# A decoder layer on eight cores: eighteen projection pieces ahead of the attention cycles, GpSimd's work at other places, the last output projection by halves

## The edit

Two more pieces (both of V) are made ahead of the cycles: 18 instead of 16. The remaining 18 are dealt out anew, one K piece or two V pieces to each cycle; before, cycle 0 had two V pieces and cycle 9 two K pieces. GpSimd's memset of the ones in `v2[1]` moves from behind the query blocks to the start of the kernel, and its three casts run one after the other once the first norm is done. VectorE's subtraction for chunk 3 moves from cycle 0 to ahead of the cycles, those of chunks 4 and 5 one cycle forward. In the last output projection the reciprocal and the multiplication are done by halves (k = 0 and 1), and TensorE waits for each half.

```diff
-BEFORE = 16
-LATE = (2, 1, 1, 2, 2, 1, 1, 2, 2, 2, 2, 2)
+BEFORE = 18
+LATE = (1, 1, 2, 2, 1, 1, 2, 2, 1, 1, 2, 2)
...
-LOWS = {3: 0, 4: 3, 5: 7}
+LOWS = {4: 2, 5: 6}
...
             def out_project():
                 te.wait_ge(num_steps, 3)
-                te.wait_ge(o2_ready, 1)
                 for k in range(KD):
+                    te.wait_ge(o2_ready, k + 1)
                     mm = te.matmul(A[0][:, 0:D], o2T[:, k, :], wo2[:, k, :], start=False, stop=k == KD - 1)
...
             turn_rows()
-            pieces(14, 15)
+            pieces(14, 16)
             cross_queries()
-            pieces(15, BEFORE)
+            pieces(16, BEFORE)
...
             magnitudes(3)
-            take_pieces(14, 15)
+            take_pieces(14, 16)
...
-            take_pieces(15, BEFORE)
+            take_pieces(16, BEFORE)
...
-            ge.memset(v2[0][:, :, :, 1:3, :], 1.0).then_inc(set_den, 1)
+            for b in range(B):
+                ge.memset(v2[b][:, :, :, 1:3, :], 1.0).then_inc(set_den, 1)
...
-            late_high(3)
-            ge.wait_ge(qbd_ready[0], 2)
-            ge.memset(v2[1][:, :, :, 1:3, :], 1.0).then_inc(set_den, 1)
-            late_high(4)
-            late_high(5)
+            ge.wait_ge(y1_normed, 1)
+            for n in range(FIRST_LATE, CHUNKS):
+                late_high(n)
...
             queries()
+            split_low(3)
...
-            ve.reciprocal(rec[:, :, :], rec[:, :, :]).then_inc(den_steps, 1)
+            ve.reciprocal(rec[:, 0, :], rec[:, 0, :]).then_inc(den_steps, 1)
             ve.wait_ge(num_steps, 5)
             ve.tensor_tensor(num[:, :, :], num[:, :, :], num_high[:, :, :], ALU.add).then_inc(num_steps, 1)
             ve.wait_ge(den_steps, 8)
             ve.wait_ge(num_steps, 6)
-            ve.tensor_tensor(o2T[:, :, SLOT:SLOT + SEQ], num[:, :, :], rec[:, :, :], ALU.mult).then_inc(o2_ready, 1)
+            ve.tensor_tensor(o2T[:, 0, SLOT:SLOT + SEQ], num[:, 0, :], rec[:, 0, :], ALU.mult).then_inc(o2_ready, 1)
+            ve.reciprocal(rec[:, 1, :], rec[:, 1, :]).then_inc(den_steps, 1)
+            ve.wait_ge(den_steps, 9)
+            ve.tensor_tensor(o2T[:, 1, SLOT:SLOT + SEQ], num[:, 1, :], rec[:, 1, :], ALU.mult).then_inc(o2_ready, 1)
```

## The computation

```python
# x: (16, 56, 256), ctx_2048: (16, 1500, 256), 16 heads of 16
x = layernorm(x + self_attention(x))
q, k, v = x @ Wq.T + bq, ctx_2048 @ Wk.T + bk, ctx_2048 @ Wv.T + bv     # by heads
scores = clip(q @ k^T / 4, -50, 50); masked ones -50
probs = softmax(scores)
delta = clip(residual_scale, 0, 0.3) * ((probs @ v) @ Wo.T + bo)
x = layernorm(x + layernorm(delta, gamma, beta))
x = layernorm(x + ffn(x))
```

## The kernel as it stood

| | |
|---|---|
| time, median of 3 runs | 105.1 us (104.76 to 105.16) |
| profiled execution, its own time | 104.79 us |
| span of its slowest core | 103.0 us (cores 101.6 to 103.0) |
| TensorE matmul busy | 92.2 us, 90% |
| VectorE busy | 66.1 us, 64% |
| ScalarE busy | 56.5 us, 55% |
| GpSimd busy | 19.3 us, 19% |

### Its profile

How to read it: one execution, slowest core, us unless ns; L and a number is a source line. 1 busy time by engine, 2 the same in 40 slices (tenths; PEclk the granted TensorE clock), 3 DMA queues, 4 the chain that set the end, 5 groups by cost and what they waited for, 6 DMA issues and landing times.

```text
span 103.0 us, 3696 instructions; the slowest of 8 cores (101.6 to 103.0 us)
## 1 busy us (share of the span) xinstructions
PE 92.2 (90%) x1623; PEld 71.1 (69%) x1623; DVE 66.1 (64%) x152; ACT 56.5 (55%) x98; POOL 19.3 (19%) x25
## 2 busy tenths in 40 slices
PE   5999959999999987999999999999799898997900
PEld 2344938869888886687998779998499774434800
DVE  5104997847154209965688799987938554777661
ACT  5003545737387857786876788687556920007400
POOL 7522970020014198000000000000000000260020
PEclk9999999999999999999999999999999999999997
DMA  2789999999971000000000000000000000000001
GB/s 64 211 188 290 303 307 291 356 299 329 272 240 50 0 0 0 6 10 0 6 6 0 6 0 6 6 0 6 0 6 0 6 0 0 0 0 6 0 0 45
DMA packets 3023, 8.54 MB, mean 83 GB/s; under 512 B 463, under 2 KB 1215, under 8 KB 2752
## 3 DMA queue, kind: packets, MB, share of 16 engines
q1 hardware_dynamic: 2936, 8.25, 26.4%
q10 hardware_dynamic: 72, 0.06, 0.2%
HBM read 8.20 MB, written 0.11 MB: 81 GB/s over the span
## 4 chain that ended last, share of the span: by engine, by line
PE 72%; issue 11%; ACT 6%; DVE 5%; POOL 2%; POOLq 1%; DVEq 0%; ACTq 0%
PE SC L619 15%; PE SC L655 13%; PE SC L624 11%; PE A L678 10%; PE SC L702 7%; ACT P L850 3%; PE A L624 3%; PE A L619 3%; POOL small L969 2%; ACT kst L812 1%; PE SC L459 1%; PE SC L522 1%; PE SC L578 1%; PE A L696 1%; PE SC L531 1%
## 5 line engine op out<-in xcount | busy, mean ns | idle before, releaser
L850 ACT ACTIVATE P<-SC,mbias,mscale 125x896 f32<-125x896 f32 (+1 forms) x25 | 25.3, 1066 | 8.6 <-PE SC L655 8.6
L1158 DVE TENSOR_SCALAR P<-P 125x896 f32<-125x896 f32 (+1 forms) x25 | 16.3, 658 | 11.3 <-ACT P L850 11.1
L655 PE MATMUL SC<-qbd,kst 32*125 32x112 f32 x384 | 13.7, 279 | 1.7 <-ACT kst L812 0.8
L655 PEld LDWEIGHTS SC<-qbd,kst 32*125 32x125 f32 x384 | 11.6, 183 | 4.5 <-ACT P L850 1.6
L702 PE MATMUL SC<-warm_w 128*128 128x512 bf16 x46 | 13.2, 447 | 1.1 <-DVE warm_w L1038 1.1
L969 POOL TENSOR_TENSOR small<-small,neg_half 128x1 f32<-128x1 f32 x4 | 2.2, 553 | 55.2 <-DVE small L1219 47.5
L678 PE MATMUL A<-P,v 125*32 125x56 f32 x768 | 12.2, 214 | 0.3 <-ACT v L815 0.3
L678 PEld LDWEIGHTS A<-P,v 125*32 125x32 f32 x768 | 10.4, 110 | 1.6 <-issue 0.4
L702 PEld LDWEIGHTS SC<-warm_w 128*128 128x128 bf16 x46 | 5.0, 112 | 7.8 <-issue 3.3
L812 ACT ACTIVATE kst<-SC,consts_sb 128x500 f32<-128x500 f32 x10 | 6.8, 675 | 3.6 <-PE SC L619 3.5
L624 PE MATMUL SC<-wv_hi,chi 128*125 128x256 f32 x36 | 7.8, 307 | 0.0
(11 more groups left out here) (196 smaller groups left out, 150.0 us busy)
## 6 DMA issues: line engine op xcount, KB each, us to landing
craw<-in_ctx_in SPq DMA_DIRECT2D x5, 500.0 KB, 10.4
up_raw<-in_w_up SPq DMA_DIRECT2D x1, 1024.0 KB, 13.8
down_raw<-in_w_down SPq DMA_DIRECT2D x1, 1024.0 KB, 16.5
rl<-in_rows_late SPq DMA_DIRECT2D x1, 640.0 KB, 12.9
first_sb<-in_first SPq DMA_DIRECT2D x1, 512.0 KB, 3.7
wo<-in_w_o SPq DMA_DIRECT2D x2, 256.0 KB, 11.5
half<-in_values SPq DMA_DIRECT2D x1, 506.0 KB, 7.4
wk_raw<-in_w_k SPq DMA_DIRECT2D x1, 256.0 KB, 8.7
```

Source lines behind the costliest of these rows:

```text
L655: mm = te.matmul(S[rg][0:CT, n:n + PAIR], kst[b][rows_g, r, CT * (i + h):CT * (i + h) + CT], qbd[rows_g, b, r, :, :], start=h == r == 0, s ...
L850: se.activation(o[:, g, :], S4[0:CT, g, n:n + HQ], ACT.Exp, bias=mbias[:, t:t + 1], scale=mscale[:, t:t + 1]).then_inc(p2_exp, 1)
L1158: ve.tensor_scalar(part, part, EXP_MAX, EXP_MIN, ALU.min, ALU.max).then_inc(p2_clip, 1)
```

## Forecast, written ahead of the run

The prediction took TensorE, busy for 90% of the span, to set the pace, with the chain of waits through its pieces, scores and products. 1.1 - 1.4 - 0.3 - 0.25 = -0.85 us gave 104.2 us, range 103.5 to 104.9.

## Timing with the edit

Faster: a run takes 1.2% less time than it did.

| | before | after |
|---|---|---|
| time, median (lowest to highest) | 105.08 us (104.76 to 105.16) | 103.78 us (103.55 to 103.92) |
| ratio of the times | | 0.988, 95% interval 0.9852 to 0.9907 |
| span of the profiled core | 103.0 us | 102.0 us |

The account below looks back on a forecast made before the run.

Parts of the forecast that it names:

- four terms: Whole kernel: first scores +1.1 us, cycle 9 -1.4, cycle 1 -0.3, the end -0.25; sum -0.85 us.
- cycle 9 no longer has two K pieces: Cycle 9: one K piece instead of two saves half of 2.95 us, less the shorter cycle's waits, about -1.4 us.
- the cost of two more V pieces ahead of the cycles: Ahead of the first scores: two V pieces take 1.61 us, 0.45 of it filling idle time, so about +1.1 us.
- Cycle 1: K piece in cycle 1: no wait for its chunk's low part, about 1.5 us instead of 1.82, so -0.3 us.
- The end: Last output projection: halves hide 0.56 us of products, less about 0.3 of added fixed cost on VectorE, so -0.25 us.
- Cycles with one K piece and with two V pieces: Other cycles: one K piece stands for two V pieces, 1.5 against 1.6 us, no difference.
- Its second memset: GpSimd: the second memset falls into idle time; no term in the sum.
- The price named for the other side: Ahead of first scores: GpSimd's casts stretch VectorE by 1.5 us, cycle 0 starts 2.6 us late, 105.7 us; slower 0.08.

## Afterwards

### Why the prediction was right in its mechanism and short in its size

The change made the kernel 1.3 us faster, 105.08 to 103.78 us. 104.2 us had been forecast, 103.5 to 104.9, with -0.85 us as the sum of four terms. The measurements below are stretches of the chain of waits in the profile.

**The main cause: cycle 9 no longer has two K pieces.** The forecast took -1.4 us for it, and the chain shows -1.35 (5.69 to 4.34 us). With the old dealing put into the changed kernel cycle 9 took 5.70 us again and the kernel 104.62 us; with just one K piece moved from cycle 8 to cycle 9 it took 104.99 us. The reason lies in the floor of a cycle. The next scores go to the PSUM banks that the exponentials read, so a cycle is at least scores plus exponentials: 3.28 us in a cycle left without any piece, where TensorE stood idle for the exponentials. With one K piece instead TensorE's own work made that cycle 3.56 us, just above the floor. A second K piece finds no idle time to fill and costs all of its 1.35 us or so, while the cycle that it was taken from gives back 0.2 to 0.3.

Cycle 9 is still the longest at 4.34 us. The scores of cycle 10 are the first to read the K piece made in cycle 9, so TensorE waits 0.77 us while ScalarE takes it out of PSUM (L812). That wait stood there before too, 0.77 us, and so it drops out of the difference. No run here moved that last K piece to an earlier cycle.

**The step that was mis-sized: the cost of two more V pieces ahead of the cycles.** The forecast said +1.1 us, the chain shows +0.68 (0.62 from first matmul to first matmul). It took 1.14 us for the query projection and 1.61 us for two V pieces, set that against the 3.20 us from the last K piece to the first scores, and so found 0.45 us of idle time to fill. But the 1.14 us runs to the modelled end of the projection's last matmul, and the next piece starts before that; and the 1.61 us was read inside the cycles, where two V pieces take longer than they do here. The timeline of the kernel before reads:

```profile
33.16 0.48 PE L624 MATMUL A<-wv_hi,chi 128*125 128x256 f32 x2
...
34.31 1.13 PE L578 MATMUL SC<-qkr,wq 128*128 128x128 f32 x8 [0.20 <-ACT qkr L887]
...
35.20 0.47 PE L624 MATMUL A<-wv_hi,chi 128*125 128x256 f32 x2
...
36.40 1.14 PE L655 MATMUL SC<-qbd,kst 32*125 32x112 f32 x32 [0.26 <-ACT qbd L893]
```

And that of the changed kernel, with two V pieces in each place:

```profile
33.39 0.48 PE L624 MATMUL A<-wv_hi,chi 128*125 128x256 f32 x2
...
34.88 1.05 PE L578 MATMUL SC<-qkr,wq 128*128 128x128 f32 x8
...
35.69 0.48 PE L624 MATMUL SC<-wv_hi,chi 128*125 128x256 f32 x2
...
37.24 1.14 PE L655 MATMUL SC<-qbd,kst 32*125 32x112 f32 x32
```

The first two V pieces of the changed kernel take 1.49 us from start to start (34.88 - 33.39), so one is put at 0.75 us, an estimate. By it TensorE was idle in the kernel before for about 0.40 us ahead of the projection (34.31 - 33.16 - 0.75) and 0.45 us ahead of the scores (36.40 - 35.20 - 0.75), together 0.85 us and not 0.45. Most of the difference is the projection, 1.14 us by its length and 0.89 to the start of the next piece (35.20 - 34.31). All four pieces of the changed kernel take 3.04 us, 0.76 each; two of them less 0.85 make +0.67, and as the projection's place shrank from 0.89 to 0.81 us, about +0.6 is left. The rows say the same directly: from the first V matmul to the first scores it is 3.24 us before and 3.85 after, +0.61. The Trainium skill, Perfetto Trace Analysis, section "Tensor Engine Instruction (MATMUL, LD_WEIGHTS)", says that the profile's end of a matmul is computed from its size and an SBUF delay, and not observed. This trace fits that: the projection's matmuls span 1.13 us from 34.31 to 35.44, but the piece behind them starts at 35.20, 0.24 us before that end. It doesn't show whether the end is modelled too late or the two overlap.

**Cycle 1.** Forecast -0.3 us, measured -0.28: the first K piece of chunk 3 had waited in cycle 1 for the low part that VectorE makes, as the timeline of the kernel before shows:

```profile
43.00 0.30 PEld L619 LDWEIGHTS SC<-clo,wk_hi 128*128 128x128 f32 x2 [0.42 <-DVE clo L980]
```

With the split made ahead of the cycles the piece takes 1.58 us, not 1.82. With the old dealing put back and the early split kept, the cycle stayed at 3.61 us, and with GpSimd's old order at 3.62. So this gain needs neither, and the split's place is what is left; no run put that alone back.

**The end.** Forecast -0.25 us, measured -0.25 in the chain: two reciprocals of 0.50 us instead of one of 0.85 cost VectorE time, but the first half of the matmuls runs beside the second reciprocal and multiplication. The forecast put 0.3 us for VectorE's added cost, without a row for it, and 0.56 for the hidden half. From the start of the first reciprocal VectorE was done after 1.61 us instead of 1.37 (+0.24), and the norm's statistics followed 0.89 us later instead of 1.38 (-0.49). With the whole form put back the stretch to the norm's statistics was 0.24 us longer and the kernel took 104.09 us.

**What was forecast as nothing, and was nothing.** Cycles with one K piece and with two V pieces are nearly alike: in cycles 2 to 7, where three cycles swapped one for the other, the time was 21.64 us before and 21.69 after. GpSimd's new order left the time alone: with only that put back the kernel took 103.84 us. Its second memset did fall into idle time: after both memsets (0.98 to 6.23 us) GpSimd still waits 0.61 us for the first part of the context, whose cast starts at 8.77 us. The price named for the other side, casts in a row that stretch VectorE ahead of the first scores, didn't come: the three casts took 2.97 us and ended at 34.83, before VectorE's query blocks began at 35.52.

The four terms as measured make 0.68 - 1.35 - 0.28 - 0.25 = -1.20 us, and with the small rest of the other stretches -1.24 in the traces, against 1.3 in the times. What the remaining 0.06 is isn't settled; it is inside the interval of the ratio.

### What to carry to other kernels

Where each step of a pipeline has a floor that another engine sets, deal the filler work so that each step gets just what fills it; here a second piece in one step was paid in full, and the step that lost it gave back only what stood above the floor. Count idle time on TensorE from the start of one group of matmuls to the start of the next, not by their lengths. An operation of another engine that becomes twice as fast, as the norm step did here (1.08 to 0.41 us), is worth nothing until a row shows who waits for it.

### What the runs showed of the hardware that was not expected

Two of VectorE's operations with one SBUF input and scalars were held up by GpSimd's casts: the norm step took 1.08 us beside a cast and 0.41 alone, a clip 1.12 and 0.63. The casts paid as well: 0.99 us each alone (2.97 for three), 1.19 each beside the clips (2.38 for two). A memset of GpSimd beside VectorE's subtraction of two SBUF operands did nothing: the subtraction took 1.19 us with it and 1.19 us without. The Trainium skill, SBUF — State Buffer, section "Who interferes with whom", says that VectorE's operations with a scalar can run in modes that take a pair of ports shared with GpSimd, and that an operation with two SBUF inputs meets only GpSimd instructions that read SBUF. Both pairs here agree with it; no run has the subtraction beside a cast.
